# Reordering the next batch's key and query projections, their bounce through memory, and the copy of the turned tokens, in a cross-attention and feed-forward kernel

### What is the reference?

```python
def _L0_xattn_ref(src, dst, mask, Wq, Wk, Wv, Wo, rel_bias):   # src = ctx_1024, dst = layernorm(x)
    q = (dst @ Wq.T).reshape(B, T_q, H, D_K)       # 8 x 100 x 16 x 16
    k = (src @ Wk.T).reshape(B, T_k, H, D_K)       # 8 x 361 x 16 x 16
    v = (src @ Wv.T).reshape(B, T_k, H, D_K)
    scores = jnp.einsum('bqhd,bkhd->bhqk', q, k) + bias[None]
    scores = jnp.where(mask, scores, -1000000000.0)
    attn = jax.nn.softmax(scores, axis=-1)
    out = jnp.einsum('bhqk,bkhd->bqhd', attn, v).reshape(B, T_q, H * D_K)
    return out @ Wo.T

x = x + _L0_xattn_ref(ctx_1024, _layernorm(x), mask, Wq, Wk, Wv, Wo, rel_bias)
x = x + _L0_ffn_ref(_layernorm(x), w_gate, w_up, w_down)   # every intermediate rounded to a scale from its own maximum
return x
```

### What does the change do?

The steps of the query projection and of the first half of the key projection are exchanged (queries from step 0 to step 2, first keys from steps 1 and 2 to steps 0 and 1). VectorE makes the low part of the first keys 3 steps after the projection begins instead of 4. SyncE stores and loads the first keys before it stores and loads the queries. The turned tokens are copied out of their bank at step 15 of the batch that runs, instead of at step 0 of the next.

```diff
-        Q_STEP, K_STEPS, V_STEPS, R_STEP, WEIGH_STEP, WO_STEP, XT_STEP = 0, (1, 5), (9, 10, 12), 5, 3, 13, 14
+        Q_STEP, K_STEPS, V_STEPS, R_STEP, WEIGH_STEP, WO_STEP, XT_STEP = 2, (0, 5), (9, 10, 12), 5, 3, 13, 14
@@ SyncE
             for b in range(1, B):
                 if 1 < b < B - 1:
                     load_ctx(b + 1)
+                store_k(b, 0)
+                spread_k(b, 0)
                 store_q(b)
-                store_k(b, 0)
                 spread_q(b)
-                spread_k(b, 0)
                 if b == 1:
                     load_ctx(2)
                 elif b < B // 2 - 1:
@@ ScalarE
-                if 1 <= b < B // 2 and h == 0:
-                    copy_turned(b, bank[O_BANKS[b % 2]])
+                if b + 1 < B // 2 and h == XT_STEP + 1:
+                    copy_turned(b + 1, bank[O_BANKS[(b + 1) % 2]])
@@ VectorE
                     if h == Q_STEP + 3:
                         queries_low(b + 1, bk)
-                    if h == K_STEPS[0] + 4:
+                    if h == K_STEPS[0] + 3:
                         keys_low(b + 1, 0, bank[O_BANKS[b % 2]])
```

### What does the profiler show before the change?

One profiled execution on the slowest core, in us unless ns is written; L12 is line 12 of the kernel. 1 busy time (PEld: TensorE's weight loads), 2 busy tenths in 40 slices (PEclk: granted clock), 3 DMA queues, 4 the chain that ended last, 5 costly groups with the idle time before them and its releaser, 6 DMA issues.

```text
span 274.0 us, 6062 instructions
## 1 busy us (share of the span) xinstructions
PE 227.4 (83%) x2027; PEld 187.0 (68%) x2027; DVE 200.4 (73%) x575; ACT 174.5 (64%) x471; POOL 136.5 (50%) x136
## 2 busy tenths in 40 slices
PE   3998879699998996999998998977989993037992
PEld 2667667578776875868777776666869993026992
DVE  6354864597876894587797785767587799898982
ACT  1254876576785873687696695777474599491700
POOL 0165397578898878396989687750300000200000
PEclk9999999899999998999999999999999999557999
DMA  6475576864766836656956546400000000000003
GB/s 172 101 226 189 129 176 176 297 156 129 186 174 171 265 103 164 156 144 166 279 152 158 136 121 162 111 0 2 0 2 0 1 4 0 0 0 0 0 7 115
DMA packets 17050, 31.04 MB, mean 113 GB/s; under 512 B 2440, under 2 KB 12152, under 8 KB 17020
## 3 DMA queue, kind: packets, MB, share of 16 engines
q1 hardware_dynamic: 16526, 30.49, 41.2%
q10 hardware_dynamic: 494, 0.16, 0.3%
HBM read 23.17 MB, written 7.47 MB: 112 GB/s over the span
## 4 chain that ended last, share of the span: by engine, by line
PE 57%; DVE 13%; issue 12%; DMA 6%; ACT 6%; SPq 3%; POOL 1%; DVEq 0%; ACTq 0%; POOLq 0%
PE bank L522 12%; PE bank L503 6%; PE bank L489 6%; PE bank L482 6%; PE bank L732 5%; PE bank L540 5%; PE bank L719 4%; ACT region_z L811 3%; PE bank L559 3%; PE bank L452 2%; DMA x_sb<-in_x 2%; DMA k_rows<-region_k 2%; PE bank L476 2%; DMA region_z<-in_onehot 2%; SPq L287 2%
## 5 line engine op out<-in xcount | busy, mean ns | idle before, releaser
L380 POOL TENSOR_TENSOR region_z<-region_bias,mask_add 100x722 f32<-100x722 f32 x64 | 95.8, 1515 | 24.9 <-DVE nmax L1013 19.6
L811 ACT ACTIVATE region_z<-region_z,nmax 100x361 f32<-100x361 f32 x128 | 76.3, 599 | 12.5 <-DVE nmax L1013 12.1
L522 PEld LDWEIGHTS bank<-ident_sb,region_z 100*121 100x121 f32 x384 | 55.5, 187 | 27.2 <-issue 18.3
L522 PE MATMUL bank<-ident_sb,region_z 100*121 100x100 f32 x384 | 64.8, 278 | 8.0 <-ACT region_z L811 5.2
L1013 DVE CUSTOM_DVE_ANT_0 region_z<-bank,region_z 100x361 f32<-100x361 f32 x128 | 64.7, 522 | 5.3 <-PE bank L503 5.3
L503 PE MATMUL bank<-region_k,region_q 128*100 128x362 f32 x128 | 50.4, 396 | 10.3 <-issue 6.7
L1022 DVE COPY region_v<-bank 121x300 f32<-121x300 f32 x64 | 30.0, 469 | 28.7 <-PE bank L522 28.6
L819 ACT COPY region_v<-bank 121x300 f32<-121x300 f32 x64 | 25.8, 403 | 24.5 <-PE bank L522 22.7
L503 PEld LDWEIGHTS bank<-region_k,region_q 128*100 128x100 f32 x128 | 21.8, 171 | 13.1 <-issue 7.6
L719 PE MATMUL bank<-region_q,region_k 128*128 128x400 f32 x144 | 27.1, 345 | 1.4 <-ACT region_q L909 1.3
L459 PE MATMUL bank<-warm_sb 128*128 128x400 f32 x43 | 13.5, 477 | 17.3 <-DVE region_bias L1308 16.0
(11 more groups left out here) (134 smaller groups left out, 347.3 us busy)
## 6 DMA issues: line engine op xcount, KB each, us to landing
region_k<-k_rows SPq DMA_DIRECT2D x28, 362.0 KB, 5.0
k_rows<-region_k SPq DMA_DIRECT2D x14, 362.0 KB, 4.6
region_c<-in_ctxT SPq DMA_DIRECT2D x8, 363.0 KB, 6.3
region_q<-q_rows SPq DMA_DIRECT2D x56, 50.0 KB, 2.0
region_bias<-rel_row SPq DMA_DIRECT2D x8, 282.0 KB
q_rows<-region_k SPq DMA_DIRECT2D x7, 200.0 KB, 2.7
x_sb<-in_x SPq DMA_DIRECT2D x4, 200.0 KB
out_y<-x_sb SPq DMA_DIRECT2D x4, 200.0 KB
```

Of the source, the lines that this page charges most:

```text
L380: nc.gpsimd.tensor_tensor(mbias[:, k % 4], bias_sb[:, 2 * p:2 * p + 2, :], mask_add[:, b:b + 1, :].to_broadcast([TQ, 2, TK]), ALU.add).the ...
L522: mm = nc.tensor.transpose(bk[0:KT, t * TQ:(t + 1) * TQ], prob[:, n % PSLOTS, t * KT:(t + 1) * KT], ident_sb[0:TQ, 0:TQ])
L811: nc.scalar.activation(prob[:, n % PSLOTS, 0:TK], prob[:, n % PSLOTS, 0:TK], ACT.Exp, bias=nmax[:, n % PSLOTS:n % PSLOTS + 1], scale=-1.0, ...
```

### What were the times without the change?

| | |
|---|---|
| median of 3 runs | 278.46 us |
| profiled execution, own time | 275.92 us |
| its span | 274.0 us |
| mean granted TensorE clock | 0.956 of full speed |
| busy, PE / DVE / ACT / POOL | 83% / 73% / 64% / 50% |
| chain that ended last: PE / DVE / issue / DMA / ACT / SPq | 57% / 13% / 12% / 6% / 6% / 3% |
| k store / k load / q store / q load, issue to landing | 4.6 / 5.0 / 2.7 / 2.0 us |

### Faster or slower?

Change in run time: +11.2%.

The changed kernel takes 306.54 us (median of 4 runs, 303.37 to 307.86) against 277.57 us for the kernel before (4 runs). The ratio is 1.112, with a 95% interval of 1.100 to 1.124: the change makes the kernel 29 us slower. Medians here are of all executions; ratios leave out those over 1.5% above the fastest of the same kernel, and take the kernel before as it was timed in the same session.

What follows compares the result with a forecast made beforehand. The bounce of the next batch's queries and keys was taken to bind at batch boundaries. 278.5 us + 1.3 (waits handed to queries) + 3.5 (first boundary's x load), less a little, made about 282.5 us, range 276 to 288.

Steps and rivals of the forecast that it cites:

- the wait passes from keys to queries: At the batch boundaries, TensorE's wait for key loads becomes one for query loads: 8 us in place of 6.7, so +1.3.
- The size of that wait: At each of seven boundaries, last query in 12.7 to 13.8 us after first store, wanted at 11.6: about 1.1 us or more.
- store landing about 2.6: In SyncE's queue after the key load issues, the query store was to take about 2.6 us to land.
- The other terms: In SyncE's queue: key store landing about 3.0 us, key load issues 1.2, eight query load issues 3.7 to 4.8, last landing 2.0.
- the need: At a batch boundary, TensorE wants the last key and the last query at about 11.6 us after the first store.
- The x load behind the first boundary: Behind the first boundary, second key store and x load stand behind later query loads: about 3.5 us later, nearly all kept.
- the later query projection saves tenths: The later query projection, together with the earlier token copy, was to save only tenths of a us.
- earlier token copy: Copying the tokens earlier, together with the later query projection, was to save only tenths of a us.
- The way to the other side: Stores land at their shortest, queries arrive as wanted, most of the 6.7 us of waits goes: about 273 us.

### Why was the prediction wrong?

The prediction was 282.5 us with a range of 276 to 288; measured were 306.5. The main cause of the outcome is that the changed order stores the next batch's queries behind 724 KB of key loads. There it takes 5.1 us to land and not 2.1, and the query loads, which wait for it, come too late at every batch boundary. With that store alone moved ahead of the key loads the kernel took 270.4 us, 36 us less than changed and 7 us less than before. In TensorE's own time the profiled execution's 32 us more are 15.8 us of longer waits at the batch boundaries and 17.0 us of slower work, most of it at half clock around them.

- **That the wait passes from keys to queries, and is not removed: right.** The prediction said that the serial queue would stop for the key store's landing and bring the queries last, at all seven boundaries. The changed kernel waits for the query loads at all seven (before: at five, 6.7 us in all).
- **The size of that wait: wrong, and the step that failed is the term "store landing about 2.6".** It took 5.1 us at the median. The other terms held, taken at the fourth boundary: key store 2.9 us (3.0 said), key load issues 1.1 (1.2), eight query load issues 3.6 (3.7 to 4.8), last landing 2.0 (2.0); and the need was well placed (11.5 us after the first store, 11.6 said). I had taken the store's time from a place where no key loads ran beside it; the change puts it right behind them. The sum erred once the other way: a landing is counted from the start of its issue, so the eighth issue, 0.4 us, was counted twice. The forecast used 1.1 us a boundary, the low end of its own 12.7 to 13.8 us; 1.1 + 2.5 - 0.4 makes 3.2, which is what was measured. So the waits came to 22.5 us and not 8.
- **A term was missing: TensorE's clock.** The prediction priced waits as waits. Around the end of each of the seven the granted clock fell, to means of 0.50 to 0.65 over the next 3 or 4 us, and TensorE's busy time rose by 17.0 us for the same instructions. The profile before had already shown it once at a boundary: behind its longest wait for keys, 2.35 us, the clock was 0.58 for 4 us (see the line below), while it stayed at 1.00 behind those of 0.65, 1.10, 1.20 and 1.40. With eight filler matmuls ahead of the wait, which leave the transfers as they are, five of the seven boundaries kept full clock and the kernel took 300.1 us: of the 29 us, 6 to 12 are the clock's (6 by the medians of all runs, 12 by the two profiled ones). The filler took 14 us off TensorE's other work for that gain, so the 17 us of busy time are not worth 17; the likely reason, not shown, is that part of the slow work lies beside transfers that take as long anyway. The Trainium skill, "TensorE: Matmul & The Clock Gate", section "HAM oscillation — how this bites in real kernels", tells of a kernel whose tensor engine drops to half clock over each wait for a DMA, so that its next tile starts slow. The traces agree for the matmuls behind all seven waits; the clock itself was still full at the end of four of them (as in the wait of 2.88 us that ended at 121.68) and fell up to 1.3 us later.

The kernel before, 107 to 111 us, behind its longest wait at a boundary (window, length, TensorE's busy time first, granted clock third from the end):

```profile
107.00:111.00 4.00, 3.98 (x13) 3.34 (x14) 0.54 (x2) 1.08 (x4) 1.45 (x2) 0.58 0.42 108
```

- **The x load behind the first boundary, +3.5 us nearly all kept: right that it moves, wrong as a term of its own.** It was issued 4.6 us later (49.02 against 44.41; 3.5 said), and the wait behind it ended 4.3 us later (56.27 against 51.98). But 3.1 of these are the first boundary's own later scores (44.27 against 41.17), and TensorE's wait there fell from 2.49 to 1.40 us. The chain that ended last ran through this load before (44.41 to 50.42); in the changed kernel it doesn't.
- **That the later query projection saves tenths: wrong in sign.** With the queue's old order put back and only the projections exchanged, the kernel still took 302.9 us. The queries' store then came 9.4 us ahead of need, 11.9 before. I had swapped the two slots in my head, 1.8 us for 1.8 us; measured, the keys' store gained 1.4 us on the need in the changed kernel (from 10.1 to 11.5 us ahead of it), and the queries' lost 2.5. That run has the earlier token copy in it too; no run moved the copy by itself, so whether it saves the tenths that were said stays open.
- **The way to the other side was there, 273 us said.** The prediction named it as the case in which both stores land at their shortest (2.8 and 2.0 us); the one swap that sent the query store ahead of the key loads let it land in 2.1 us and gave 270.4.

Neither half of the change is harmless: the queue's order alone makes 314.3 us, the projections alone 302.9, both 306.5. They don't add: with the queue's order alone the chain from the key store to the last query load starts 10.1 us ahead of the need, with both changes 11.5. Keys first pays only together with a query store that is neither held back nor slowed by the key loads.

### What carries over to other kernels?

When a change reorders DMAs in one queue, price each transfer beside what it will now run with, and not from the rows where it ran alone: a 200 KB store went from 2.1 to 5.1 us by standing behind 724 KB of loads. If several transfers of a bounce wait for one point of need, send out every store that is ready before the first load, as the store has a second trip behind it: that swap took the kernel from 306.5 to 270.4 us. And price a wait that is made longer twice, as the wait and as the stretch at half clock that may follow.

### What the hardware did that I had not expected

- The query store, issued right behind the key loads, landed with the end of their traffic from either issuing queue: 5.1 us at the median from SyncE's and 4.5 from ScalarE's, against 2.1 when sent ahead of them.
- At the batch boundaries of the kernel before, the changed one and the two with half of the change (the queue's order or the projections alone), every wait of TensorE of 2.35 to 5.3 us had behind it a stretch with a mean clock of 0.50 to 0.67, and none of those of 0.65 to 1.40 us. But a wait of 1.40 us for the x load, 12 us behind the changed kernel's first boundary, was followed by 0.53 too (57 to 59 us), and one of 2.25 us, with the queue's order alone, was followed by full clock (57 to 61 us), so the length of the last wait alone doesn't decide it. With 1.69 us of filler matmuls in front, waits of 1.36, 1.45, 1.84 and 2.32 us were followed by full clock, and those of 2.65 and 2.92 were not; with 2.95 us in front, one of 2.00 was not. Nearly doubling the filler brought nothing (301.1 against 300.1 us).
- Two edits that lose 25 and 37 us by themselves lose 29 together, and gain 7 once a single DMA is moved.
